# First pipeline of a four-layer graph network: second transposes and feed-forward products one step later, one bias sum on another engine, a narrower power

**Profiler page.** The page is one execution under the profiler, slowest core; times in us unless marked ns, Lnnn a source line. Parts: engine busy times, 40 slices in busy tenths (PEclk is TensorE's granted clock), DMA queues, the critical chain, the costliest instruction groups (busy, mean ns, idle before and its releaser), DMA issues. The chain is left out here.

```text
span 2802.5 us, 46205 instructions
## 1 busy us (share of the span) xinstructions
PE 2262.2 (81%) x12335; PEld 1598.5 (57%) x12335; DVE 2135.2 (76%) x7999; ACT 1785.0 (64%) x3624; POOL 2109.2 (75%) x1659
## 2 busy tenths in 40 slices
PE   2999999999999999988971465666998889487874
PEld 1767667676666666766751454533666666344442
DVE  3777777777777777888863699957899999488886
ACT  2788887887777777544531477743788888433331
POOL 5899999989999998577782587758757773457775
PEclk9999999999999999999985688878999999787786
DMA  3434332222222211133337666625456664201110
GB/s 72 93 103 115 108 96 87 80 65 62 63 62 63 62 59 51 35 40 40 45 39 222 205 195 200 182 82 162 154 180 201 199 198 168 80 23 34 35 37 24
DMA packets 289688, 281.61 MB, mean 100 GB/s; under 512 B 52607, under 2 KB 201455, under 8 KB 289450
## 3 DMA queue, kind: packets, MB, share of 16 engines
q1 hardware_dynamic: 246249, 234.17, 27.2%
q0 software_dynamic: 43200, 44.70, 8.3%
HBM read 137.89 MB, written 142.34 MB: 100 GB/s over the span
## 5 line engine op out<-in xcount | busy, mean ns | idle before, releaser
L621 POOL TENSOR_TENSOR rn<-chv,mhalf 128x4 f32<-128x4 f32 (+2 forms) x368 | 738.7, 2017 | 289.5 <-DVE chv L1654 135.0
L874 PE MATMUL pm<-Wf,gT 128*128 128x128 f32 x3936 | 459.5, 275 | 0.0
L874 PEld LDWEIGHTS pm<-Wf,gT 128*128 128x128 f32 x3936 | 451.3, 192 | 12.9 <-issue 12.9
L842 PE MATMUL pm3a<-w_n,Wf 128*128 128x512 f32 x492 | 264.2, 619 | 21.7 <-ACT gT L1048 21.4
L1127 ACT ACTIVATE w_n<-pT,cols 128x512 f32<-128x512 f32 x123 | 95.6, 777 | 245.1 <-PE pT L807 245.1
L842 PE MATMUL pm3b<-w_n,Wf 128*128 128x512 f32 x492 | 251.2, 592 | 0.0
L807 PE MATMUL pT<-ident,w_xh 128*128 128x128 f32 x1032 | 167.2, 286 | 97.7 <-DVE w_xh L1390 46.5
L807 PEld LDWEIGHTS pT<-ident,w_xh 128*128 128x128 f32 x1032 | 119.2, 143 | 180.2 <-DVE w_xh L1390 73.3
L1048 ACT ACTIVATE gT<-pm3a,bf1c 128x512 f32<-128x512 f32 x246 | 167.3, 680 | 52.3 <-PE pm3a L842 52.3
L1052 ACT ACTIVATE oB<-ub,ynm 128x128 f32<-128x128 f32 x392 | 181.2, 489 | 0.0
L1384 DVE SCALAR_TENSOR_TENSOR rn<-chs,rn 128x4 f32<-128x4 f32 x127 | 22.3, 176 | 201.4 <-POOL rn L621 201.4
(11 more groups left out here) (340 smaller groups left out, 6330.5 us busy)
## 6 DMA issues: line engine op xcount, KB each, us to landing
table_y<-oB SPq DMA_DIRECT2D x97, 256.0 KB, 2.0
xin<-in_x_dram SPq DMA_DIRECT2D x66, 256.0 KB, 2.7
table_c<-oA SPq DMA_DIRECT2D x65, 256.0 KB, 2.0
out_dram<-s2b SPq DMA_DIRECT2D x65, 256.0 KB
table_y<-X SPq DMA_DIRECT2D x51, 256.0 KB, 4.0
gT<-table_y SPq DMA_DIRECT2D x38, 256.0 KB, 4.2
xin<-table_b SPq DMA_DIRECT2D x34, 256.0 KB, 3.3
table_b<-s2b SPq DMA_DIRECT2D x33, 256.0 KB
```

The lines of the kernel that those rows point to most:

```text
L621: return POOL.tensor_tensor(out, in_, mhalf[:, 0:in_.shape[-1]], ALU.pow)
L842: pe.matmul(pm3[c % 2][:], Wf1[:, c * P:(c + 1) * P], f(w["n2"][:]), start=True, stop=True).then_inc(mm3_done, 1)
L874: mm = pe.matmul(pm4[:, r * D:(r + 1) * D], gT[:, c, r * P:(r + 1) * P], Wf2[:, c, :], start=(c == 0 and r == 0), stop=(c == 3), skip_grou ...
```

**Timings so far.**

| what | value |
|---|---|
| time, median of 3 | 2803.38 us (2800.11 to 2809.32) |
| profiled execution | 2804.76 us, span 2802.5 us |
| TensorE busy | 2262.2 us (81%) |
| VectorE busy | 2135.2 us (76%) |
| GpSimd busy | 2109.2 us (75%) |
| ScalarE busy | 1785.0 us (64%) |

**Computes.**

```python
xn = layernorm(x, g1, b1)
msg = relu(xn[src] + edge_attr)
aggr = segment_sum(msg, dst, num_segments=N)
h = (1.0 + eps_gin) * xn + aggr
h = relu(h @ Wg1 + bg1) @ Wg2 + bg2
x1 = x + h
xn2 = layernorm(x1, g2, b2)
f = gelu(xn2 @ Wf1 + bf1) @ Wf2 + bf2       # 128 -> 512 -> 128
x = _layernorm(x_in + x1 + f)
```

**Modification.** The second transposes, their pass on ScalarE (`n2`) and the first feed-forward product of a group move from the end of one step into the next, and the sixteen products of the second feed-forward matrix move a step later (`tail`, lag 4), split in two halves. The products of each step are put in a new order on TensorE, and the passes on ScalarE likewise. On VectorE the sum `ub` and its statistics move ahead of the variances, the statistics of a new group to the step before; VectorE takes the sum `xc_ring` from GpSimd. GpSimd raises only as many columns to the power as the step uses.

```diff
@@ -119,10 +119,12 @@
         self.turn = stage(1, NG)
         self.mid = stage(2, M)
         self.ffn = stage(3, M)
+        self.tail = stage(4, M)
         self.out = stage(5, M)
         self.add = s - 6 - NG if 0 <= s - 6 - NG < EG else None
         self.put = s - 7 - NG if 0 <= s - 7 - NG < EG else None
         self.side = lambda lag: UNIT_AT.get(s - lag)
+        self.width = 12 if s + 1 in UNIT_AT else 8 if s < NG else 4
 
 
 class Group:
@@ -656,8 +658,6 @@
                     pool.wait_ge(x_loaded[m % 3], 16 * (m // 3 + 1))
                     ge(pool, x1_made, m - 1)
                     POOL.tensor_tensor(xb_ring[m % 2], xin3[m % 3], bcast(bg2r), ALU.add).then_inc(xb_made, 1)
-                    ge(pool, s_made, m - 1)
-                    POOL.tensor_tensor(xc_ring[m % 2], xin3[m % 3], bcast(bf2r), ALU.add).then_inc(xc_made, 1)
 
                 for ahead in (3, 2):
                     u = UNIT_AT.get(s + ahead)
@@ -680,7 +680,7 @@
                     ge(pool, xA_made, s - 5 - NG)
                     last = [u for u in range(UNITS) if unit_start(u) <= s - 1]
                     ge(pool, xhe_made, len(last))
-                    inverse_root(rn[:, s % 2, 0, 0:12], vv[:, 0:12]).then_inc(powc, 1)
+                    inverse_root(rn[:, s % 2, 0, 0:q.width], vv[:, 0:q.width]).then_inc(powc, 1)
                 if s < ET // 2:
                     map_scatter(2 * s)
                     map_scatter(2 * s + 1)
@@ -833,7 +833,7 @@
             pe.wait_ge(setup_dve, SETUP_DVE)
 
             def step(q):
-                mi, ba = q.mid, q.ffn
+                mi, ba, ta = q.mid, q.ffn, q.tail
 
                 def mm3(c):
                     if c == 0:
@@ -841,6 +841,13 @@
                     ge(pe, gelu_made, 4 * ba + c - 1)
                     pe.matmul(pm3[c % 2][:], Wf1[:, c * P:(c + 1) * P], f(w["n2"][:]), start=True,
                               stop=True).then_inc(mm3_done, 1)
+
+                def mm4(c):
+                    pe.wait_ge(gelu_made, 4 * ta + c + 1)
+                    for r in range(R):
+                        mm = pe.matmul(pm4[:, r * D:(r + 1) * D], gT[:, c, r * P:(r + 1) * P], Wf2[:, c, :],
+                                       start=(c == 0 and r == 0), stop=(c == 3), skip_group_check=True)
+                    return mm
 
                 if mi is not None:
                     if mi < NG:
@@ -851,33 +858,28 @@
                         h = HT[:, edge_of(mi) * G:(edge_of(mi) + 1) * G]
                     ge(pe, r_made, mi)
                     pe.matmul(pm1[:], Wg1[:], h, start=True, stop=True).then_inc(mm1_done, 1)
-                if ba is not None:
-                    mm3(0)
-                    mm3(1)
+                if ta is not None:
+                    ge(pe, u_made, ta)
+                    mm4(0)
+                    mm4(1)
                 if mi is not None:
                     pe.wait_ge(r_made, mi + 1)
                     ge(pe, x1_made, mi)
                     rows_times(pm2, w["r"], Wg2[:]).then_inc(mm2_done, 1)
                 if ba is not None:
-                    mm3(2)
-                    mm3(3)
+                    pe.wait_ge(xh2_made, ba + 1)
+                    ge(pe, n2_made, ba)
+                    transposes(pT2, lambda r: w["xh2"][:, r, :]).then_inc(t2_done, 1)
+                if ta is not None:
+                    mm4(2)
+                    mm4(3).then_inc(mm4_done, 1)
+                if ba is not None:
+                    mm3(0)
+                    mm3(1)
                 if q.turn is not None:
                     pe.wait_ge(xh1_made, q.turn + 1)
                     ge(pe, h_made, q.turn)
                     transposes(pT1, lambda r: w["xh1"][:, r, :]).then_inc(t1_done, 1)
-                if ba is not None:
-                    ge(pe, u_made, ba)
-                    for c in range(4):
-
-                        pe.wait_ge(gelu_made, 4 * ba + c + 1)
-                        for r in range(R):
-                            mm = pe.matmul(pm4[:, r * D:(r + 1) * D], gT[:, c, r * P:(r + 1) * P], Wf2[:, c, :],
-                                           start=(c == 0 and r == 0), stop=(c == 3), skip_group_check=True)
-                    mm.then_inc(mm4_done, 1)
-                if mi is not None:
-                    pe.wait_ge(xh2_made, mi + 1)
-                    ge(pe, n2_made, mi)
-                    transposes(pT2, lambda r: w["xh2"][:, r, :]).then_inc(t2_done, 1)
                 u = q.side(0)
                 if u is not None:
                     pe.wait_ge(xhe_made, u + 1)
@@ -889,6 +891,9 @@
                     pe.wait_ge(attr_loaded[u % 2], 16 * (u // 2 + (1 if u < EG - 1 else 4)))
                     pe.wait_ge(ms_made, u + 1)
                     transposes(pG, lambda r: at[:, u % 2, r, :]).then_inc(ta_done, 1)
+                if ba is not None:
+                    mm3(2)
+                    mm3(3)
 
                 if q.add is not None:
                     k = q.add
@@ -1078,30 +1083,10 @@
                         last = A.activation(w["xh1"][:, r, :], x[:, r, :], ACT.Identity,
                                             scale=rn[:, b, 0, 4 + r:5 + r], bias=rn[:, b, 1, 4 + r:5 + r])
                     last.then_inc(xh1_made, 1)
-                gelu(0)
-                gelu(1)
-                u = q.side(3)
-                if u is not None and u < EG:
-                    act.wait_ge(ma_made, u + 1)
-                    ge(act, sum_made, u)
-                    A.activation(f(w["msg"][:]), f(w["ma"][:]), ACT.Relu).then_inc(msg_made, 1)
-                u = q.side(1)
-                if u is not None and u < EG:
-                    act.wait_ge(te_done, u + 1)
-                    ge(act, ma_made, u)
-                    A.activation(f(w["ms"][:]), pG[:], ACT.Identity, bias=col["b1"], scale=col["g1"]).then_inc(ms_made, 1)
-                if ou is not None and ou < NG:
-                    act.wait_ge(ynm_made, s)
-                    ge(act, y_stored[ou % 2], 16 * (ou // 2))
-                    y_rows([0])
-                gelu(2)
-                if ou is not None and ou < NG:
-                    y_rows([1])
-                gelu(3)
-                if q.turn is not None:
-                    act.wait_ge(t1_done, q.turn + 1)
-                    ge(act, mm1_done, q.turn)
-                    A.activation(f(w["h"][:]), pT1[:], ACT.Identity, bias=b1s, scale=g1s).then_inc(h_made, 1)
+                if ba is not None:
+                    act.wait_ge(t2_done, ba + 1)
+                    ge(act, mm3_done, 4 * ba)
+                    A.activation(f(w["n2"][:]), pT2[:], ACT.Identity, bias=col["b2"], scale=col["g2"]).then_inc(n2_made, 1)
                 u = q.side(0)
                 if u is not None:
                     act.wait_ge(nm_made, s)
@@ -1112,6 +1097,30 @@
                         last = A.activation(w["xhs"][:, r, :], rows, ACT.Identity, scale=rn[:, b, 0, 8 + r:9 + r],
                                             bias=rn[:, b, 1, 8 + r:9 + r])
                     last.then_inc(xhe_made, 1)
+                u = q.side(1)
+                if u is not None and u < EG:
+                    act.wait_ge(te_done, u + 1)
+                    ge(act, ma_made, u)
+                    A.activation(f(w["ms"][:]), pG[:], ACT.Identity, bias=col["b1"], scale=col["g1"]).then_inc(ms_made, 1)
+                if ou is not None and ou < NG:
+                    act.wait_ge(ynm_made, s)
+                    ge(act, y_stored[ou % 2], 16 * (ou // 2))
+                    y_rows([0, 1])
+                gelu(0)
+                gelu(1)
+                if q.turn is not None:
+                    act.wait_ge(t1_done, q.turn + 1)
+                    ge(act, mm1_done, q.turn)
+                    A.activation(f(w["h"][:]), pT1[:], ACT.Identity, bias=b1s, scale=g1s).then_inc(h_made, 1)
+                if ou is not None and ou < NG:
+                    y_rows([2, 3])
+                u = q.side(3)
+                if u is not None and u < EG:
+                    act.wait_ge(ma_made, u + 1)
+                    ge(act, sum_made, u)
+                    A.activation(f(w["msg"][:]), f(w["ma"][:]), ACT.Relu).then_inc(msg_made, 1)
+                gelu(2)
+                gelu(3)
                 if ou is not None and ou >= NG:
                     act.wait_ge(nm_made, s)
                     b = (s - 1) % 2
@@ -1119,12 +1128,6 @@
                         last = A.activation(X[:, R * edge_of(ou) + r, :], ub[:, ou % 2, r, :], ACT.Identity,
                                             scale=rn[:, b, 0, r:r + 1], bias=rn[:, b, 1, r:r + 1])
                     last.then_inc(xA_made, 1)
-                if ou is not None and ou < NG:
-                    y_rows([2, 3])
-                if mi is not None:
-                    act.wait_ge(t2_done, mi + 1)
-                    ge(act, mm3_done, 4 * mi)
-                    A.activation(f(w["n2"][:]), pT2[:], ACT.Identity, bias=col["b2"], scale=col["g2"]).then_inc(n2_made, 1)
```

(36 more changed lines are left out.)

**Estimate beforehand.** It took TensorE and GpSimd to bound the node steps, with TensorE setting the pace after the change. 98 node steps save 68 us and edge steps about 5 us: 2803.4 - 73 = 2730 us, range 2698 to 2770 us.

**Effect.** Run time went up by 2.1%.

| | before | changed |
|---|---|---|
| time, median | 2803.4 us | 2863.4 us (2861.5 to 2865.6) |
| ratio | | 1.0212, 95% interval 1.0193 to 1.023 |
| profiled execution | span 2802.5 us | span 2861.8 us |

The change makes the kernel 60 us slower. The page of the changed kernel: span, busy time of each engine, and the granted clock in 40 slices.

A forecast was written before the change was run, and what follows sets the result against it.

The forecast's parts named there:

- GpSimd bounds the kernel too, and its relief shortens the step: Node steps: GpSimd bounds besides TensorE; moving a 1.28 us bias sum and narrowing the power cuts its 10.94 us to 9.4.
- the narrower power: GpSimd's power in node steps: 8 columns fewer every second step, saving 0.6 us there, 0.3 us on average.
- VectorE has room for another sum of 0.69 us: VectorE in node steps: 8.0 us of work becomes 8.7 us, 9.2 or more with gaps, so it does not bound.
- TensorE then sets the pace, the hidden waits shrink, and a node step takes 10.25 us: Node steps: TensorE, 10.5 us busy, becomes the limit; the half-step split shrinks hidden waits, saving 0.69 us a step, 68 us.
- The strongest way to be slower: the first normalisation's factors come late, 11.2 us a step: Node steps: late VectorE factors delay ScalarE's queue and TensorE stands, about 2829 us in all; any slowdown had chance 0.05.
- Edge steps lose about 5 us: The 25 edge steps: the narrower power takes about 5 us off their time in all.

**Why the prediction was wrong.**

The prediction was 2730 us, from 2698 to 2770 us, with a chance of 0.90 for faster. The kernel took 2863.4 us, 60 us more than the 2803.4 us of before.

**The main cause.** The change made TensorE wait for one sum on VectorE. In 24 steps, every other one of the first fifty, the transposes of an edge unit into the PSUM bank `pG` must wait until VectorE has read the unit before out of that bank (the sum `w_ma`, 0.68 us of work). Counted from VectorE's sum `x1` in the same step, the change put four more pieces of VectorE's list ahead of that sum, which began 2.0 us later, and let TensorE reach the transposes 2.7 us earlier. TensorE then stood 4.7 us and worked the next 4.6 us at a granted clock of 0.50. With that sum alone moved ahead of `x1`, and nothing else altered, the kernel took 2697.9 us: the 165.5 us between are the cost of that place in the list. VectorE and GpSimd take their queues strictly first in, first out by the Trainium skill, "PSUM — Partial Sum Buffer", section "Engine vs sequencer instructions"; the trace agrees, with `w_ma` begun 8.2 us after `x1`, at its place behind the second layer norm's scaled rows (`xh2`), although its inputs were made a step before.

**"GpSimd bounds the kernel too, and its relief shortens the step": right in the wait, not in every term.** With only the bias sum moved and the power narrowed, the kernel took 2746.5 us, 57 us less. But the narrower power was to save GpSimd 0.3 us in each node step, and did not. GpSimd's three widths of the power in the changed kernel, 300 to 1,000 us:

```profile
L623 POOL TENSOR_TENSOR rn<-chv,mhalf 128x12 f32<-128x12 f32 x28 | 78.5, 2803 | 0.0
L623 POOL TENSOR_TENSOR rn<-chv,mhalf 128x4 f32<-128x4 f32 x59 | 74.5, 1263 | 128.1 <-DVE chv L1389 127.5
...
L623 POOL TENSOR_TENSOR rn<-chv,mhalf 128x8 f32<-128x8 f32 x30 | 59.7, 1990 | 0.0
```

In a pair of steps the powers take 2 * 1.26 + 1.99 + 2.80 = 7.3 us, against 2 * (1.08 + 2.27) = 6.7 us before (means 1075 and 2269 ns). The powers of 4 and of 12 columns take longer than before; why was not tested. With the bias sum moved and the power narrowed alone, the powers of a pair took 6.7 us, no less than before. So in a node step the moved bias sum was the whole relief.

**"VectorE has room for another sum of 0.69 us": right.** In the kernel with the early message sum it did the same work, busy for 173 of 200 us, in 10.2 us a step. With the bias sum put back on GpSimd the changed kernel became slower, not faster: 2893.2 us.

**"TensorE then sets the pace, the hidden waits shrink, and a node step takes 10.25 us": this is the step that failed.** It was reasoned from the main chain of products only. Late in the pipeline, where no unit forms messages, a step took 10.0 us, and with the message sum early the first steps took 10.2 us, so the size was good where nothing waited; but 24 pairs of steps with the wait took 27.3 us each instead of 20.4. The edge units that share the steps were never checked against the new order: who overwrites the bank, who reads it last, and where each stands in its list. The warning sign was in the kernel text, a wait of the transposes on the sum of the unit before, and in the trace of before: `w_ma` ended at 390.75 us and the transposes began at 390.90, the same 0.15 us after it as in the changed kernel, where they wait for it. So there was no slack at all, and the change moved both ends against each other. With the bias sum moved and the power narrowed alone, and all products in their old places, the sum ended 0.49 us before the transposes and nothing waited.

**"The strongest way to be slower: the first normalisation's factors come late, 11.2 us a step": the wrong wait.** ScalarE does wait for those factors, 29 us in 23 waits between 800 and 1,060 us, but those were the fast steps. The costly wait was on the entry just ahead of them in VectorE's list, the message sum.

**The clock was left out.** It was 1.00 in all node steps before, and the prediction has no term for it. With five unused products in each hole, which kept it at 1.00, the changed kernel took 2809.7 us, so 54 of the 165 us were the halved clock behind the hole, and the other 112 us the waiting.

**"Edge steps lose about 5 us": mis-sized.** The 24 edge steps took 20 us less (300.8 to 280.7 us). Nearly all of them have no side unit, so the second power shrinks from 12 columns to 4 in every step, where a node step keeps 8 or 12. With the bias sum moved and the power narrowed alone they took 16 us less; the bias sum is made in node steps only, so those 16 us are the narrower power's, and at most 4 us the new order's.

**What to carry to other kernels.**

When a deeper pipeline reorders two engines, list every buffer that both touch, the seldom used ones too, and write down for each the time from a common event to its last read and to its next overwrite. Where the overwrite already follows the read by no more than the hand-over itself (0.15 us here), there is no slack, whatever the wait list says, and a change that moves the two against each other is a wait. In an in-order list, put short work whose inputs are a step old at the head, where the engine waits for something else anyway: 0.68 us of work in the wrong place cost 165 us. And judge a mixed change by stretches: here the late node steps became 8% faster and the early ones 24% slower.
